# Eight row buffers, four early up loads and on-chip copies of down weights in a mixture-of-experts vision kernel

**Profile.** How to read it: one execution, slowest core, us unless ns; L and a number is a source line. 1 busy time by engine, 2 the same in 40 slices (tenths; PEclk the granted TensorE clock), 3 DMA queues, 4 the chain that set the end, 5 groups by cost and what they waited for, 6 DMA issues and landing times.

```text
span 351.5 us, 10944 instructions
## 1 busy us (share of the span) xinstructions
PE 324.4 (92%) x4009; PEld 296.0 (84%) x4009; DVE 178.4 (51%) x534; ACT 149.3 (42%) x460; POOL 171.2 (49%) x235
## 2 busy tenths in 40 slices
PE   3899996999999999999989999999899999996990
PEld 3688885888888889999889999999889999995990
DVE  4467786898889967665532775211211111110351
ACT  1022321343334447787834733346545555551110
POOL 3576996777777774445310047700222333333324
PEclk9999998999999999999999999999999999998997
DMA  8835566699755621111000038753799999992001
GB/s 275 277 119 142 160 202 188 180 252 267 221 173 171 219 57 40 37 41 42 2 0 3 0 91 253 231 98 105 205 260 251 253 254 236 238 303 63 4 8 14
DMA packets 39452, 52.14 MB, mean 148 GB/s; under 512 B 9324, under 2 KB 30585, under 8 KB 39401
## 3 DMA queue, kind: packets, MB, share of 16 engines
q1 hardware_dynamic: 34873, 46.04, 44.1%
q0 software_dynamic: 4528, 5.41, 7.7%
HBM read 42.48 MB, written 9.67 MB: 148 GB/s over the span
## 4 chain that ended last, share of the span: by engine, by line
PE 54%; DVE 17%; SPq 11%; issue 7%; DMA 6%; POOL 2%; DVEq 1%; ACT 1%; POOLq 1%
PE up_banks L663 8%; PE score_banks L680 8%; PE up_banks L671 5%; PE conv_bank L544 5%; SPq L418 5%; DVE ARENA L973 4%; DMA ARENA<-packed_tokens 4%; PE up_banks L680 3%; DVE MX L1037 2%; PE score_banks L611 2%; PE conv_bank L680 2%; PE vo_bank L629 2%; PE qk_bank L680 2%; DVE XN L973 2%; SPq L416 2%
## 5 line engine op out<-in xcount | busy, mean ns | idle before, releaser
L1455 POOL DMA_INDIRECT out<-ARENA,SLOT_ROWS x22 | 33.9, 1543 | 85.2 <-DVE ARENA L1343 55.4
L544 PE MATMUL conv_bank<-ARENA 128*128 128x192 f32 x216 | 41.7, 346 | 7.4 <-DMA ARENA<-in_conv_w 5.4
L544 PEld LDWEIGHTS conv_bank<-ARENA 128*128 128x128 f32 x216 | 37.4, 202 | 8.3 <-DMA ARENA<-in_conv_w 5.4
L914 ACT ACTIVATE HT<-up_banks,B1T 128x128 f32<-128x128 f32 x108 | 29.9, 375 | 34.1 <-PE up_banks L671 34.1
L1407 POOL TENSOR_TENSOR ARENA<-ARENA,R 128x768 f32<-128x768 f32 x16 | 23.9, 1496 | 32.6 <-DVE R L1053 32.3
L1340 DVE TENSOR_TENSOR ARENA<-conv_bank,B 128x192 f32<-128x192 f32 (+1 forms) x13 | 4.6, 357 | 53.3 <-PE conv_bank L680 51.3
L1445 POOL DMA_INDIRECT packed_tokens<-XN,SLOT x18 | 17.7, 985 | 23.6 <-DVE SLOT L1204 18.4
L1395 POOL TENSOR_TENSOR ARENA<-QK,GM 128x432 f32<-128x432 f32 x32 | 29.0, 927 | 0.0
L680 PE MATMUL score_banks<-W,HT 128*128 128x192 f32 x156 | 28.6, 333 | 0.3 <-issue 0.3
L663 PE MATMUL up_banks<-XN2T,W 128*128 128x128 f32 x216 | 27.0, 275 | 0.0
L680 PEld LDWEIGHTS score_banks<-W,HT 128*128 128x128 f32 x156 | 25.1, 190 | 1.6 <-issue 0.5
(11 more groups left out here) (223 smaller groups left out, 770.5 us busy)
## 6 DMA issues: line engine op xcount, KB each, us to landing
ARENA<-in_patches SPq DMA_DIRECT2D x18, 384.0 KB, 3.8
ARENA<-in_w SPq DMA_DIRECT2D x18, 384.0 KB, 3.5
ARENA<-v_rows SPq DMA_DIRECT2D x96, 54.0 KB
W<-in_w SPq DMA_DIRECT2D x9, 576.0 KB, 5.8
ARENA<-in_w_rest SPq DMA_DIRECT2D x36, 96.0 KB, 3.7
packed_tokens<-ZERO POOLq DMA_DIRECT2D x1, 2134.0 KB
ARENA<-packed_tokens SPq DMA_DIRECT2D x22, 97.0 KB, 3.4
v_rows<-ARENA SPq DMA_DIRECT2D x18, 96.0 KB, 1.6
```

Of the source, the lines that this page charges most:

```text
L544: last = pe.matmul(conv_bank[:, 0:D], PT[t % 2][:, c * P:c * P + P], CW[:, c * D:c * D + D], start=c == 0, stop=c == KC - 1)
L914: last = act.activation(h[:, to:to + P], half(banks, g)[:, c * P:c * P + P], ACT.Gelu, bias=b1[:, bias:bias + 1])
L1455: pool.indirect_dma_start(out, bass.IndirectOffsetOnAxis(ap=SLOT_ROWS[:, 2 * n + 1:2 * n + 2].bitcast(I32), axis=0), YR[n % RING], None, b ...
```

**Starting point.**

| | us |
|---|---|
| Time, median of 3 (lowest to highest) | 349.76 (349.21 to 351.26) |
| The profiled execution's own time | 353.34 |
| Its span | 351.5 |
| TensorE busy | 324.4 (92%) |
| VectorE busy | 178.4 (51%) |
| GpSimd busy | 171.2 (49%) |
| ScalarE busy | 149.3 (42%) |
| DMA | 52.14 MB, mean 148 GB/s |

**Task.**

```python
h = patch_conv(x) + conv_b + pos                    # 2304 tokens x 192
h = h + attention(layernorm(h))                     # 12 heads, softmax over the queries
xt = layernorm(h)
route_prob = softmax(xt @ Ws + bs)                  # 9 experts, 192 -> 768 -> 192
p, routes = max(route_prob), argmax(route_prob)
out_e = gelu(xt @ W1[e] + b1[e]) @ W2[e] + b2[e]
common, sel = out_0, out_routes
final = where(routes == 0, common, p * sel + (1 - p) * common)
return h + final
```

**Patch.** The rows of groups get eight buffers, `XF`, in place of four, so a group's rows are loaded once the group eight before it has been transposed. SyncE asks for the up weights of both halves of the first two split groups right after those of the first two groups, ahead of the first base stores; they go into the second half of `QK`, and the other four into `XN2T`. These other four are loaded one in each round of the loop from pair 8 on. The down weights of the second halves no longer come by DMA from HBM: VectorE copies them from `W2` in SBUF in four of its rounds.

```diff
+ROWS_RING = 8
...
-        XF = [cut(ROW) for _ in range(RING)]
+        XF = [cut(ROW) for _ in range(ROWS_RING)]
...
-        WUP = [XN2T[:, i * WCOLS:(i + 1) * WCOLS] for i in range(4)]
-        WUP += [QK[:, 2 * TOKENS + i * WCOLS:2 * TOKENS + (i + 1) * WCOLS] for i in range(4)]
+        WUP = [QK[:, 2 * TOKENS + i * WCOLS:2 * TOKENS + (i + 1) * WCOLS] for i in range(4)]
+        WUP += [XN2T[:, i * WCOLS:(i + 1) * WCOLS] for i in range(4)]
...
             def load_group(n):
-                if n >= RING:
-                    sp.wait_ge(ffn_t_done, n - RING + 1)
-                sp.dma_start(XF[n % RING], packed[n * P:(n + 1) * P]).then_inc(xr_in[n % RING], 16)
+                if n >= ROWS_RING:
+                    sp.wait_ge(ffn_t_done, n - ROWS_RING + 1)
+                sp.dma_start(XF[n % ROWS_RING], packed[n * P:(n + 1) * P]).then_inc(xr_in[n % ROWS_RING], 16)
...
                 if n == WHOLE and h == 0:
                     sp.wait_ge(groups_ready, 2)
+                    sp.wait_ge(kr_ready, FOURS)
+                elif n == WHOLE + 2 and h == 0:
                     sp.wait_ge(f1_done, 2 * TILES)
-                    sp.wait_ge(kr_ready, FOURS)
...
             for n in range(2):
                 load_group_up(n)
+
+            for n in range(WHOLE, WHOLE + 2):
+                for h in range(2):
+                    load_half_up(n, h)
             for t in range(BASES_FIRST):
                 store_base(t)
...
             for t in range(BASES_FIRST, TILES):
                 store_base(t)
-            half_ups = [(n, h) for n in range(WHOLE, GROUPS) for h in range(2)]
-            for k, pair in enumerate(two_by_two(RING, WHOLE)):
+            for n in range(RING, ROWS_RING):
+                load_group(n)
+            half_ups = [(n, h) for n in range(WHOLE + 2, GROUPS) for h in range(2)]
+            for pair in two_by_two(RING, WHOLE):
                 for n in pair:
-                    load_group(n)
+                    if n + RING < GROUPS:
+                        load_group(n + RING)
                 for n in pair:
                     load_group_up(n)
-
-                load_half_up(*half_ups[k])
-            loaded = len(two_by_two(RING, WHOLE))
-            for pair in two_by_two(WHOLE):
-                for n in pair:
-                    load_group(n)
-                if pair[0] == WHOLE:
-                    for n, h in half_ups[loaded:]:
-                        load_half_up(n, h)
-                    for n in range(WHOLE, GROUPS):
-                        load_half_down(n)
+                if pair[0] >= 2 * RING and half_ups:
+                    load_half_up(*half_ups.pop(0))
+            for n, h in half_ups:
+                load_half_up(n, h)
...
-                pe.wait_ge(down_w_in[n - WHOLE], 16)
+                pe.wait_ge(down_w_copied, n - WHOLE + 1)
...
+            def copy_down(n):
+
+                expert = dve.value_load(half_expert(n, 1), min_val=0, max_val=EXPERTS - 1)
+                if n == WHOLE:
+                    dve.wait_ge(scattered, 16 * TILES)
+                    dve.wait_ge(base_ready, TILES)
+                    dve.wait_ge(expert_w_in, 16 * EXPERTS)
+                dve.tensor_copy(WDOWN[n - WHOLE], W2[:, bass.ds(expert * FC * D, FC * D)]).then_inc(down_w_copied, 1)
+
             for pair in two_by_two(0):
+                if 2 <= pair[0] // 2 < 2 + SPLIT:
+                    copy_down(WHOLE + pair[0] // 2 - 2)
```

More of the change, by code:

```diff
@@ L341, in vit_kernel @@
         up_w_in = [sem(f"up_w_in{i}") for i in range(SPLIT)]
-        down_w_in = [sem(f"down_w_in{i}") for i in range(SPLIT)]
+        down_w_copied = sem("down_w_copied")
         split_up_done = sem("split_up_done")
@@ L358, in vit_kernel @@
         scattered = sem("scattered")
-        xr_in = [sem(f"xr_in{i}") for i in range(RING)]
+        xr_in = [sem(f"xr_in{i}") for i in range(ROWS_RING)]
         rows_tagged = sem("rows_tagged")
@@ L714, in transpose_group @@
             def transpose_group(n):
-                pe.wait_ge(xr_in[n % RING], 16 * (n // RING + 1))
+                pe.wait_ge(xr_in[n % ROWS_RING], 16 * (n // ROWS_RING + 1))
                 if n >= 2:
@@ L719, in transpose_group @@
                     pe.wait_ge(groups_ready, 1)
-                transpose_tile(XF[n % RING], vo_bank if n % 2 else turn_bank).then_inc(ffn_t_done, 1)
+                transpose_tile(XF[n % ROWS_RING], vo_bank if n % 2 else turn_bank).then_inc(ffn_t_done, 1)
             def mixer(s, place):
```

**Effect.** The kernel now needs 2.0% more time.

| | before | after |
|---|---|---|
| Median (lowest to highest), us | 350.51 (349.21 to 359.58), 4 runs | 357.41 (356.21 to 359.63), 4 runs |
| Ratio, 95% interval | | 1.0204 (1.0141 to 1.0266) |
| Span of the profiled execution, us | 351.5 | 354.3 |

The interval of the ratio lies clear of 1; whether the loss reaches 2% it leaves open.

A forecast was written before the change was run, and what follows sets the result against it. From about 240 us on, TensorE was taken to bound the kernel, waiting only for group rows. Wait +7, clock +1 and gain -6 gave +2 us on 349.8, forecast as 351.8 us, range 348.3 to 356.

The forecast's parts named there:

- The late store: In SyncE's order, four early up loads ahead of the first base store move it by 9.5 us to about 221.
- The wait of TensorE: In the common feed-forward, TensorE's down product of tile 13 waits for VectorE, stuck at its fifth base: 6 to 8 us lost.
- The lower clock behind the gap: In the common feed-forward, after TensorE's wait, a lower granted clock costs about 1 us more.
- The gain in the groups' stage: From about 240 us on, row waits of 4.8 us go and most of 1.4 us of clock returns: about 6 us.
- The sum: Over the whole kernel: +7 +1 -6 = +2 us on 349.8, with a chance of 0.58 for slower.
- the price of the early loads: In the common feed-forward before the groups: +7 us of TensorE's wait and +1 us of lower clock.
- The base: The time of the whole kernel before the change, taken as 349.8 us, to which the forecast added +2 us.

**Why the prediction was wrong.**

**The cause.** The kernel became slower (350.5 to 357.4 us, ratio 1.0204) because four loads of up weights, twelve DMA issues, were put ahead of the first base store in SyncE's order. A base store writes to `out` the rows to which the groups' results are later added. In the traces the first one moved from 5.8 to 15.2 us after the routing of experts; VectorE, which has four base buffers, waited 13.7 us for it before its fifth base and so read the common expert's result late; TensorE stood still for 7.2 us (7.9 in a second trace) where it had worked without a gap. With those loads alone put back into the later loop over pairs of groups, and all the rest of the change kept, the kernel took 346.9 us, ratio 0.9814 to the kernel before, and that wait was gone. With those loads alone added to the kernel before, TensorE waited 7.7 us at the same place, and it took 357.5 us beside 354.9 for the kernel before in the same series.

**The late store.** It was predicted that the first base store would move by 9.5 us, from the spacing of two up loads. It moved by 9.4 us, and by 9.8 in the second trace. That holds.

**The wait of TensorE.** Predicted as 6 to 8 us, through base buffers, VectorE's order and the down product of tile 13. It was 7.2 and 7.9 us at that product. With eight base buffers the wait fell to 3.7 us and moved one tile on, and with the early loads cut to 64 columns the store landed in 2.5 us in place of 5.5 and the wait was 6.1 us: the issue time is the main part. The Trainium skill, *DMA: Bandwidth & Descriptors*, section *Queues, rings and completion order*, says that on each DMA engine the descriptors of SyncE's queue are consumed in ring order. The landing times agree with it (2.5 us behind small loads, 4.0 in the kernel before, 5.5 to 6.3 behind the four full ones), though no run here parts this order from a plain sharing of the DMA engines.

**The lower clock behind the gap: the step that failed, as far as the traces show one.** It was predicted as 1 us. The same products of that stage took 33.35 us of TensorE at a granted clock of 1.00, and 34.77 and 36.06 us in the two traces of the changed kernel: 1.4 to 2.7 us more. The granted clock was 0.50, 1.2 GHz, from 225 to 230 us in the second trace, as TensorE came back from 7.9 us without work. The Trainium skill, *TensorE: Matmul & The Clock Gate*, section *What's actually happening*, calls the halved clock the default and the full one what activity releases; the trace agrees with its two levels.

**The gain in the groups' stage.** Predicted as about 6 us: 4.8 of waits for rows and some 1.2 of clock. The stage went from 112.5 and 111.9 us to 105.3, a gain of 6.6 to 7.2. The waits were 4.8 and 3.6 us and did go. TensorE's busy time fell by a further 2.5 and 3.0 us; by the granted clock about 1.7 us of it is the clock in either trace (an estimate from 0.97 and 0.86 in two stretches of 10 us in the first, 0.82 and 0.50 in two of 2.5 us in the second), and part of the rest lies in products that follow a wait. Not seen was that either of two edits takes the waits away. The early loads alone gave a stage of 105.1 us, and eight row buffers with VectorE's copies and no early loads gave 105.4. So the costly part of the change brought nothing that the other part did not bring.

**The sum.** Predicted: 7 of wait and 1 of clock lost, 6 gained, +2 us on 349.8, with a range that ended at 356. The signs of the three terms were right. The traces give +8.7 and +10.7 us for the stage with the early loads, which was put at 8, against -6.6 and -7.2: between +1.4 and +4.1. So the price of the early loads was too small, by the clock term above all. The timed ratio asks for more, +6 to +7 us. The base explains little of that: the kernel before had 349.8 us in three runs and 350.5 when it was timed beside the changed one, 0.7 of the 5.6 us by which 357.4 missed 351.8. The gain does not explain it either: without the early loads it was there in full in the times (ratio 0.9814, some 6.5 us). By the times it is the price of the early loads that was under-sized: from 0.9814 to 1.0204 and 1.0183 are 13 to 14 us, an estimate with about 4 us of uncertainty by the intervals, where 8 were predicted and the traces show 8.7 and 10.7. Between the largest net loss of the traces, +4.1, and the timed +6 to +7 us lie 2 to 3 us that no trace shows. The lower ends of the two intervals (1.0141 and 1.0118) are +4.9 and +4.1 us, so it can be less; the cause is open.

**What stays open.** The shortest runs of the two kernels are 6.4 us apart (349.2 in 48 runs, 355.6 in ten), and no trace shows an execution of the kernel before under 353 us. Two things on record narrow it down. If the traced part behind the routing is taken from the span of each kernel's shortest run, 202.2 us are left ahead of the routing in the kernel before (347.4 - 145.2), 202.6 without the early loads, 202.4 with eight base buffers and 203.0 with the early loads alone, but 204.5 in the changed kernel; these are estimates, and with ten runs this can be chance. And the mean granted clock of an execution goes with its time: it was 0.993 in the shortest run of the kernel before and 0.970 in the longest (360.9 us), and above 0.979 in 32 of the 44 runs for which it was taken, while none of the ten runs of the changed kernel lay above 0.979. Not run: the early loads put behind the base stores, and the eight row buffers without the copies of down weights.

**What to carry to other kernels.**

A load that is asked for early is free only if nothing urgent stands behind it in the order of the engine that issues it: price an early load by the time of its issues, and follow the next store in that queue to whoever waits for its buffer. If another engine stands idle for it, add the lower clock behind the gap to the price. Where two edits aim at the same wait, try each alone; here either sufficed, and the one that cost 8.7 to 10.7 us could be dropped. Take a baseline from more than three runs before a range is set on it: this one ran from 349.2 to 360.9 us.

**What was not expected of the hardware.**

- A gap of 7.2 to 7.9 us in TensorE's work cost 1.4 to 2.7 us on top of the gap. Even with the gap down to 3.7 us, in the kernel with eight base buffers, the stage's products took 36.06 us in place of 33.35, as much as behind the 7.9 us gap.
- The time from the start to the routing of experts, in code that no variant touches, ran from 204.5 to 210.8 us over eight traces, while the first stage behind it took 33.35, 33.35 and 33.34 us in the three in which TensorE had no wait there.
- With four up loads fewer in a loop at a DMA share of 0.9, and the groups begun 9.5 us later, all of 3.6 to 4.8 us of waits for rows went, with no buffer added.
